# Routed experts: the split of h into two 16-bit halves is made in token layout, and eight 16-bit transposes stand between the next tile's gate and up

## The chip, the cores and the metric

The kernel runs on one core of a Trainium2 chip. The metric is the device time of one execution in microseconds (us); lower is better. The kernel is one program for two whole layers, each a cross-attention and a feed-forward part. The change touches one stage, the routed experts of the first layer's feed-forward part.

## The reference, cut to what matters

4096 tokens (16 x 256) of 256 features go through eight experts, of which each token takes two. An expert is a gated product: silu of one product times a second product gives h, and a third product brings h back to 256 features.

```python
# DIM = 256, INTER = 512, E = 8, TOPK = 2
def _mlp(x, w1, w2, w3):
    h = jax.nn.silu(x @ w1.T) * (x @ w3.T)
    return h @ w2.T
...
for e in range(E):
    y = y + _mlp(xt, w1[e], w2[e], w3[e]) * combine[:, e:e + 1]
z = _mlp(xt, sw1, sw2, sw3)
return (y + z).reshape(shape)
```

The other parts of the reference (two attentions, the routing, the shared expert, a quantized feed-forward part in the second layer) are computed by code that the change leaves alone.

## The kernel before

Tokens are handled in tiles of 128, one token to a partition. The routed stage (`mlp_phase`, whose tiles carry the prefix `me_` in the profile) has 72 slot tiles: every slot holds a token that goes to the tile's one expert. Which expert it is stands in a table (`ETAB`), which TensorE's sequencer reads into a register twice a tile, once for gate and up and once for down (`expert`, `value_load`); the weights' addresses are worked out from it.

Numbers keep 32-bit precision by halves: a value x is split into a 16-bit high part and a 16-bit rest, and a product is the sum of three 16-bit products, high x high, high x low, low x high (`three_products`, line 99). A weight product wants its left operand with features on the partitions, so h, which comes out with tokens on the partitions (token layout), has to be transposed before down. TensorE transposes 128x128 blocks by a product with the identity (`ident` in 32 bits, `ident16` in 16), and h has FK = 4 such blocks.

A tile's steps and their engines:

- POOL gathers the tile's rows, four tiles ahead (me_xg); TensorE transposes them (me_pX, four 16-bit blocks), VectorE copies them out of PSUM (me_xt).
- TensorE: gate (me_pG, six products of 512 columns) and up (me_pU, six more).
- ScalarE: silu of gate (me_SG). VectorE: h = silu x up (me_h, 32 bits, token layout).
- TensorE: four 32-bit transposes of h (me_pH, line 1933).
- ScalarE: copy of me_pH to 16 bits, the high half (me_hh). VectorE: me_pH minus me_hh, the low half (me_hl).
- TensorE: down (me_pY, twelve products of 256 columns). VectorE: copy to me_yb, which SP stores.

Each engine has its own instruction stream, written out by hand in program order, and waits by counters (`wait`). The stream is a loop of four tiles (`steps_of`) with a first tile ahead of it and three tiles behind it. TensorE's step for tile st is, in this order: transposes of the rows of st+1, gate of st, up of st, down of st-1, transposes of h of st. The down of a tile therefore comes one tile later than its gate, and the transposes of h stand behind the down of the tile before. ScalarE's loop is cut into pieces by casts of the next layer's weights (xw_XW, line 1953), eight in all.

Of the kernel before, what the change touches and what calls it, by code (L numbers as in the profile page):

```python
# [7 lines left out]
F16 = mybir.dt.float16  # L8
# [4 lines left out]
ALU = mybir.AluOpType  # L13
# [3 lines left out]
P = 128  # L17
# [1790 lines left out]
def mlp_phase(nc, ctx, tag, n, W1, W3, W2, consts, routed, ahead):  # L1808
# [3 lines left out]
    ident, ident16, gates = consts[0], consts[1], consts[7]  # L1812
    s = Scope(nc, ctx, tag)
    SG, h = s.sb("SG", [P, F0]), s.sb("h", [P, F0])
    hh, hl = s.sb("hh", [P, FK, P], F16), s.sb("hl", [P, FK, P], F16)
    pG, pU, pH = s.ps("pG", [P, F0]), s.ps("pU", [P, F0]), s.ps("pH", [P, FK * P])
    pY = s.ps("pY", [P, D])
    gate_full, up_full = s.counter("gate_full", 1), s.counter("up_full", 1)
    silu_ready, h_ready = s.counter("silu_ready", 1), s.counter("h_ready", 1)
    ht_full, hh_ready, hl_ready = s.counter("ht_full", 1), s.counter("hh_ready", 1), s.counter("hl_ready", 1)  # L1820
    y_full, y_out = s.counter("y_full", 1), s.counter("y_out", 1)
    if routed:
        IDS, ETAB, rows_d, y_d = routed
# [26 lines left out]
    with nc.Block() as block:  # L1850
# [36 lines left out]
        @block.tensor  # L1887
        def _(pe):
            def xt_transposes(st, q, it):

                gathered[q].wait(pe, it, 16)
                xt_ready.wait(pe, st, 0)
                for part in range(2):
                    for kt in range(KD):
                        last = nc.tensor.transpose(pX[:, part, kt, :], xg[q][:, part, kt * P:(kt + 1) * P], ident16[:])
                last.then_inc(xt_full.sem, 1)

            def expert(st):

                if not routed:  # L1900
                    return bass.ds(NE, 1)
                return bass.ds(pe.value_load(ETAB[0:1, bass.ds(st, 1)], min_val=0, max_val=NE - 1), 1)

            def down(st):
                e = expert(st)
                hl_ready.wait(pe, st, 1)
                y_out.wait(pe, st, 0)
                three_products(nc, pY[:], lambda k: hh[:, k, :], lambda k: hl[:, k, :],
                               lambda k: W2[0][:, e, k, :].rearrange("p a n -> p (a n)"),
                               lambda k: W2[1][:, e, k, :].rearrange("p a n -> p (a n)"), FK).then_inc(y_full.sem, 1)  # L1910

            def step(st, q, turn, first, last_one):
                if routed:
                    if first:
                        xt_transposes(0, 0, 0)
                    if not last_one:
                        xt_transposes(st + 1, (q + 1) % 4, turn(1))
                    xt_ready.wait(pe, st, 1)
                    src = xt[q % 2]
                    ah, al = (lambda kt: src[:, 0, kt, :]), (lambda kt: src[:, 1, kt, :])  # L1920
                else:
                    ah, al = (lambda kt: XT[:, 0, kt, bass.ts(st, P)]), (lambda kt: XT[:, 1, kt, bass.ts(st, P)])
                e = expert(st)
                for out, W, full, free in ((pG, W1, gate_full, silu_ready), (pU, W3, up_full, h_ready)):
                    free.wait(pe, st, 0)
                    three_products(nc, out[:], ah, al, lambda kt: W[0][:, e, kt, :].rearrange("p a n -> p (a n)"),
                                   lambda kt: W[1][:, e, kt, :].rearrange("p a n -> p (a n)"), KD).then_inc(full.sem, 1)
                if not first:
                    down(st - 1)
                h_ready.wait(pe, st, 1)  # L1930
                hl_ready.wait(pe, st, 0)
                for k in range(FK):
                    last = nc.tensor.transpose(pH[:, k * P:(k + 1) * P], h[:, k * P:(k + 1) * P], ident[:])  # L1933
                last.then_inc(ht_full.sem, 1)
                if last_one:
                    down(st)
            steps_of(pe, n, step)

        @block.scalar
        def _(act):  # L1940
            def step(st, q, turn, first, last_one):
                gate_full.wait(act, st, 1)
                h_ready.wait(act, st, 0)
                nc.scalar.activation(SG[:], pG[:], ACT.Silu).then_inc(silu_ready.sem, 1)  # L1944
                ht_full.wait(act, st, 1)
                nc.scalar.activation(hh[:].rearrange("p k t -> p (k t)"), pH[:], ACT.Copy).then_inc(hh_ready.sem, 1)  # L1946

            def next_high(j):
                if j >= 1 and j + 1 < AHEAD:
# [21 lines left out]
        def _(dve):  # L1971
# [9 lines left out]
            def step(st, q, turn, first, last_one):  # L1981
# [5 lines left out]
                        xt_copy(st + 1, q + 1)  # L1987
                up_full.wait(dve, st, 1)
                silu_ready.wait(dve, st, 1)
                ht_full.wait(dve, st, 0)  # L1990
                nc.vector.tensor_tensor(h[:], SG[:], pU[:], ALU.mult).then_inc(h_ready.sem, 1)  # L1991
                if not first:
                    result(st - 1, (q - 1) % 4, turn(-1))
                hh_ready.wait(dve, st, 1)
                nc.vector.tensor_tensor(hl[:].rearrange("p k t -> p (k t)"), pH[:], hh[:].rearrange("p k t -> p (k t)"),
                                        ALU.subtract).then_inc(hl_ready.sem, 1)
                if last_one:
                    result(st, q, turn(0))
            steps_of(dve, n, step)
# [534 lines left out]
```

## Time and profile before

| | us |
|---|---|
| median of three runs (2151.29 to 2160.69) | 2159.74 |
| the profiled execution, its own time | 2166.03 |
| its span, first to last instruction | 2164.3 |
| routed experts, from the first transposes to the last copy | about 346 (783 to 1129) |

An arrow in brackets says how long the engine sat idle before an instruction and what ended it; "issue" is idle time with no wait that the profile shows. Durations overlap where an engine is pipelined: a matmul's record is longer than its distance to the next.

### The profile page before, as it was taken

What the parts mean: (1) busy time and instruction counts of PE and PEld (TensorE: products, weight loads), DVE (VectorE), ACT (ScalarE), POOL (GpSimd) and SP (SyncE); (2) the same over time, 40 slices, a digit from 0 to 9 for tenths busy, and PEclk for the clock granted to TensorE, in tenths of its full rate; (3) what the DMA queues carried; (4) which work ended last, traced back from release to release, by engine and by line L of the source; (5) the groups of instructions that cost most, each with busy time, mean ns of one, the idle gap of its engine ahead of it and who ended that gap; (6) DMA issues with size and microseconds to landing.
All of it is one profiled execution on the core that took longest, in us unless ns stands there. A gap on an engine that the chain in (4) does not pass through costs nothing. (4 is left out here: it accounts for less than half of the span.)

```text
span 2164.3 us, 45798 instructions
## 1 busy us (share of the span) xinstructions
PE 1746.6 (81%) x14366; PEld 1163.8 (54%) x14375; DVE 1404.5 (65%) x2930; ACT 1114.8 (52%) x2576; POOL 1031.8 (48%) x1543
## 2 busy tenths in 40 slices
PE   0588888885268879999985999999999999995456
PEld 0344444442235546666654776777776766774223
DVE  4356666674975434444434787877787778877773
ACT  1256666664632212222222666666666666667668
POOL 1555555550825832323315666666556666652003
PEclk9689999998579989999997999999999999998798
DMA  3000000000810011222213233233232332221002
GB/s 104 14 7 11 10 10 10 14 1 25 267 50 1 1 52 53 78 66 70 70 39 93 72 74 76 71 77 76 72 75 68 75 78 73 69 50 41 1 0 78
DMA packets 89344, 117.59 MB, mean 54 GB/s; under 512 B 16520, under 2 KB 58768, under 8 KB 89232
## 3 DMA queue, kind: packets, MB, share of 16 engines
q1 hardware_dynamic: 76176, 90.08, 15.5%
q0 software_dynamic: 6528, 17.83, 3.0%
q10 hardware_dynamic: 6528, 8.39, 1.2%
q8 instruction: 45, 0.74, 0.1%
q14 instruction: 67, 0.55, 0.1%
HBM read 56.36 MB, written 17.83 MB: 34 GB/s over the span
## 5 line engine op out<-in xcount | busy, mean ns | idle before, releaser
L1069 POOL TENSOR_SCALAR a_P<-a_P,a_RS 128x256 f32<-128x256 f32 x512 | 256.1, 500 | 235.2 <-DVE a_RS L1351 205.9
L1238 ACT ACTIVATE a_P<-a_pS,a_NM 128x256 f32<-128x256 f32 x512 | 238.3, 472 | 199.5 <-DVE a_NM L1347 195.7
L815 DVE TENSOR_REDUCE a_M<-a_pS 128x2 f32<-128x512 f32 x256 | 164.6, 685 | 143.3 <-PE a_pS L626 142.6
L1247 ACT ACTIVATE a_PH<-a_pT 128x512 f16<-128x512 f32 x256 | 154.4, 603 | 78.8 <-PE a_pT L1163 69.7
L1347 DVE TENSOR_REDUCE a_NM<-a_pS 128x2 f32<-128x512 f32 x256 | 174.7, 682 | 26.7 <-PE a_pS L1155 21.2
L1357 DVE TENSOR_TENSOR a_PL<-a_pT,a_PH 128x512 f16<-128x512 f32 x256 | 172.4, 674 | 15.3 <-ACT a_PH L1247 15.3
L754 ACT ACTIVATE a_PT<-a_pT 128x512 f32<-128x512 f32 x256 | 139.1, 598 | 73.2 <-PE a_pT L645 73.0
L1163 PE MATMUL a_pT<-g_ident,a_P 128*128 128x128 f32 x1024 | 155.3, 275 | 21.1 <-POOL a_P L1069 21.1
L1163 PEld LDWEIGHTS a_pT<-g_ident,a_P 128*128 128x128 f32 x1024 | 119.9, 141 | 39.1 <-POOL a_P L1069 19.7
L1946 ACT ACTIVATE me_hh<-me_pH 128x512 f16<-128x512 f32 x72 | 43.0, 597 | 175.7 <-PE me_pH L1933 175.7
L99 PE MATMUL a_pF<-a_ch,xw_XW 128*128 128x256 f16 x512 | 102.9, 285 | 32.3 <-DVE a_VL L1339 29.3
L1154 PE MATMUL a_pS<-a_KD,a_QS 128*128 128x256 f16 x512 | 126.4, 274 | 0.0
L1155 PE MATMUL a_pS<-a_KZ,a_QS 128*128 128x256 f16 x512 | 126.3, 274 | 0.0
L1991 DVE TENSOR_TENSOR me_h<-me_SG,me_pU 128x512 f32<-128x512 f32 x72 | 49.5, 687 | 98.4 <-PE me_pU L99 98.4
L99 PE MATMUL me_pG<-mo_w1h,me_xt 128*128 x288 | 98.6, 383 | 6.9 <-issue 6.9
L1238 ACT ACTIVATION_READ_ACCUMULATOR a_P<-a_pS,a_NM 128x1 f32 x512 | 102.6, 200 | 0.0
L99 PE MATMUL a_pF<-a_xh,xw_XW 128*128 128x256 f16 x512 | 99.1, 273 | 2.2 <-DVE a_k L1324 1.1
L1151 PE MATMUL a_pS<-a_maskq,g_identb 128*128 128x512 bf16 x256 | 97.9, 382 | 2.4 <-DMA a_QS<-a_QN 1.8
L99 PE MATMUL me_pU<-mo_w3h,me_xt 128*128 x288 | 98.4, 383 | 0.0
L1188 PE MATMUL a_pG<-xw_XW,a_oh 128*128 128x256 f16 x512 | 91.8, 274 | 6.2 <-DVE a_proj L1366 5.3
L1862 POOL DMA_INDIRECT me_xg<-rows,me_idx x72 | 70.4, 978 | 54.8 <-POOL me_idx L1859 52.6
L1944 ACT ACTIVATE me_SG<-me_pG 128x512 f32<-128x512 f32 x72 | 43.0, 597 | 88.3 <-PE me_pG L99 88.3
(440 smaller groups left out, 5253.8 us busy)
## 6 DMA issues: line engine op xcount, KB each, us to landing
a_KD<-a_KN SPq DMA_DIRECT2D x128, 128.0 KB, 2.3
a_QS<-a_QN SPq DMA_DIRECT2D x128, 128.0 KB, 2.3
mr_stage<-mw SPq DMA_DIRECT2D x24, 512.0 KB, 4.7
ys<-me_yb SPq DMA_DIRECT2D x72, 128.0 KB, 1.7
a_ctxin<-ctxT SPq DMA_DIRECT2D x32, 256.0 KB, 2.7
a_KZ<-a_KN SPq DMA_DIRECT2D x64, 128.0 KB, 2.3
g_X<-x SPq DMA_DIRECT2D x1, 4096.0 KB, 15.1
rows<-mr_row ACTq DMA_DIRECT2D x32, 128.0 KB, 3.7
```

The lines of the kernel that those rows point to most:

```text
L99: last = nc.tensor.matmul(out, a(kt), b(kt), start=(n == 0), stop=(n == 3 * chunks - 1))
L754: nc.scalar.activation(PT[(2 * p2 + a) % 8][:], pT[a][:], ACT.Exp, scale=float(dh) ** -0.5).then_inc(p_ready.sem, 1)
L815: nc.vector.reduce_max(M[:, :, a, p2], pS[a][:], AX.X).then_inc(s_max.sem, 1)
L1069: last = nc.gpsimd.tensor_scalar(P32[u % 4][:, a, :], P32[u % 4][:, a, :], RS[u % 4][:, a:a + 1], LIFT, ALU.mult, ALU.mult)
L1151: nc.tensor.matmul(out[:], identb[:], maskq[par][:, j:j + 1, :].broadcast_to([P, 2, S]), start=True, stop=False)
L1154: nc.tensor.matmul(out[:, a, :], q, KD2[par][a][:, p2, :], start=False, stop=False)
L1155: last = nc.tensor.matmul(out[:, a, :], q, KZ[par][a][:, p2, :], start=False, stop=(a == 1))
L1163: last = nc.tensor.transpose(pT[u % 2][:, a, kt, :], P32[u % 4][:, a, kt * P:(kt + 1) * P], ident[:])
L1238: last = nc.scalar.activation(P32[u % 4][:, a, :], pS[u % 2][:, a, :], ACT.Exp, bias=NM[u % 4][:, a:a + 1], accum_out=SM[u % 4][:, a:a + 1])
L1247: nc.scalar.activation(PH[p2 % 2][:, :, :, j * P:(j + 1) * P].rearrange("p a k q -> p (a k) q"), pT[u % 2][:].rearrange("p a k q -> p (a k ...
L1347: nc.vector.tensor_reduce(NM[u % 4][:], pS[u % 2][:], AX.X, ALU.max, negate=True).then_inc(s_max.sem, 1)
L1357: nc.vector.tensor_tensor(PL[p2 % 2][:, :, :, j * P:(j + 1) * P].rearrange(f), pT[u % 2][:].rearrange(f), PH[p2 % 2][:, :, :, j * P:(j + 1 ...
```

## The change

h is split before it is transposed. ScalarE casts h to its high half in token layout (`th`), VectorE subtracts it from h (`tl`), TensorE transposes both in 16 bits, eight blocks in place of four, into two PSUM tiles (`pH` for the high half, `pL` for the low). VectorE copies the high one out (`hh`), ScalarE the low one (`hl`). The transposes move as well: those of tile st-1 stand between gate and up of tile st. The streams of TensorE, ScalarE and VectorE are written in a new order for that.

```diff
+    th, tl = s.sb("th", [P, F0], F16), s.sb("tl", [P, F0], F16)
...
-    pG, pU, pH = s.ps("pG", [P, F0]), s.ps("pU", [P, F0]), s.ps("pH", [P, FK * P])
+    pG, pU = s.ps("pG", [P, F0]), s.ps("pU", [P, F0])
+    pH, pL = s.ps("pH", [P, FK, P], F16), s.ps("pL", [P, FK, P], F16)
...
+            def turned(st):
+                for bank, part, split, copied, full in ((pH, th, th_ready, hh_ready, high_full), (pL, tl, tl_ready, hl_ready, low_full)):
+                    split.wait(pe, st, 1)
+                    copied.wait(pe, st, 0)
+                    for k in range(FK):
+                        last = nc.tensor.transpose(bank[:, k, :], part[:, k * P:(k + 1) * P], ident16[:])
+                    last.then_inc(full.sem, 1)
+
             def down(st):
                 e = expert(st)
+                hh_ready.wait(pe, st, 1)
                 hl_ready.wait(pe, st, 1)
                 y_out.wait(pe, st, 0)
...
                 for out, W, full, free in ((pG, W1, gate_full, silu_ready), (pU, W3, up_full, h_ready)):
+                    if out is pU and not first:
+                        turned(st - 1)
                     free.wait(pe, st, 0)
...
                 if not first:
                     down(st - 1)
-                h_ready.wait(pe, st, 1)
-                hl_ready.wait(pe, st, 0)
-                for k in range(FK):
-                    last = nc.tensor.transpose(pH[:, k * P:(k + 1) * P], h[:, k * P:(k + 1) * P], ident[:])
-                last.then_inc(ht_full.sem, 1)
                 if last_one:
+                    turned(st)
                     down(st)
...
+            def copy_low(st):
+                low_full.wait(act, st, 1)
+                y_full.wait(act, st, 0)
+                nc.scalar.activation(hl[:], pL[:], ACT.Copy).then_inc(hl_ready.sem, 1)
+
             def step(st, q, turn, first, last_one):
                 gate_full.wait(act, st, 1)
                 h_ready.wait(act, st, 0)
                 nc.scalar.activation(SG[:], pG[:], ACT.Silu).then_inc(silu_ready.sem, 1)
-                ht_full.wait(act, st, 1)
-                nc.scalar.activation(hh[:].rearrange("p k t -> p (k t)"), pH[:], ACT.Copy).then_inc(hh_ready.sem, 1)
+                if not first:
+                    copy_low(st - 1)
+                h_ready.wait(act, st, 1)
+                high_full.wait(act, st, 0)
+                nc.scalar.activation(th[:], h[:], ACT.Copy).then_inc(th_ready.sem, 1)
+                if last_one:
+                    copy_low(st)
...
-                ht_full.wait(dve, st, 0)
+                th_ready.wait(dve, st, 0)
                 nc.vector.tensor_tensor(h[:], SG[:], pU[:], ALU.mult).then_inc(h_ready.sem, 1)
+                th_ready.wait(dve, st, 1)
+                low_full.wait(dve, st, 0)
+                nc.vector.tensor_tensor(tl[:], h[:], th[:], ALU.subtract).then_inc(tl_ready.sem, 1)
                 if not first:
                     result(st - 1, (q - 1) % 4, turn(-1))
-                hh_ready.wait(dve, st, 1)
-                nc.vector.tensor_tensor(hl[:].rearrange("p k t -> p (k t)"), pH[:], hh[:].rearrange("p k t -> p (k t)"),
-                                        ALU.subtract).then_inc(hl_ready.sem, 1)
+                high_full.wait(dve, st, 1)
+                nc.vector.tensor_copy(hh[:], pH[:]).then_inc(hh_ready.sem, 1)
```

On TensorE, between gate and up of a tile inside the loop (a piece of the difference; L99 is `three_products`, REGISTER_ALU a step of the sequencer that works out a weight address):

```order
 L99 MATMUL me_pG<-mo_w1l,me_xt 128x512
 L99 MATMUL me_pG<-mo_w1h,me_xt 128x512
+L1913 MATMUL me_pH<-g_ident,me_th 128x128 x4
+L1913 MATMUL me_pL<-g_ident,me_tl 128x128 x4
 L99 REGISTER_ALU
 L99 MATMUL me_pU<-mo_w3h,me_xt 128x512
```

The eight transposes of the tile before stand here now. On TensorE at the end of a tile's step, between the last product of down and the next tile (TENSOR_LOAD is the read of the expert's table):

```order
 L99 MATMUL me_pY<-mo_w2l,me_hh 128x256
 L99 MATMUL me_pY<-mo_w2h,me_hl 128x256
-L1933 MATMUL me_pH<-g_ident,me_h 128x128 x4
 L35 ISA
 L35 REGISTER_ALU
-L1895 MATMUL me_pX<-g_ident,me_xg 128x128 x4
-L1902 ISA
-L1902 TENSOR_LOAD mo_ETAB
-L1902 ISA x2
+L1899 MATMUL me_pX<-g_ident,me_xg 128x128 x4
+L1906 ISA
+L1906 TENSOR_LOAD mo_ETAB
```

The four transposes of h, and with them the wait for h, are gone from here; the rest only has new line numbers. On ScalarE, two tiles inside the loop, before:

```order
L1944 ACTIVATE me_SG<-me_pG 128x512
L1946 ACTIVATE me_hh<-me_pH 128x512
L35 REGISTER_ALU
L1944 ACTIVATE me_SG<-me_pG 128x512
L1946 ACTIVATE me_hh<-me_pH 128x512
```

and now:

```order
L1960 ACTIVATE me_SG<-me_pG 128x512
L1955 ACTIVATE me_hl<-me_pL 128x512
L1965 ACTIVATE me_th<-me_h 128x512
L35 REGISTER_ALU
L1960 ACTIVATE me_SG<-me_pG 128x512
L1955 ACTIVATE me_hl<-me_pL 128x512
```

The copy me_hl of the tile before follows directly on silu, and the cast me_th of the tile itself comes third.

## Rows read from the trace of the kernel before

**Rows 1.** The page: span and instructions of the profiled execution

```profile
span 2164.3 us, 45798 instructions
```

**Rows 2.** Stretches: from:to and length, busy per engine, PEclk, DMA share, GB/s

```profile
783.00:792.00 9.00, 7.15 (x28) 2.95 (x26) 1.53 (x3) 0.69 (x2) 4.45 (x7) 0.59 0.25 72
792.00:1100.00 308.00, 301.44 (x2088) 200.01 (x2087) 139.30 (x262) 86.25 (x139) 89.89 (x135) 1.00 0.21 64
```

**Rows 3.** Groups, 800 to 1110 us: busy us, mean ns | idle before, releaser

```profile
L1991 DVE TENSOR_TENSOR me_h<-me_SG,me_pU 128x512 f32<-128x512 f32 x66 | 45.4, 687 | 86.6 <-PE me_pU L99 86.6
...
L1946 ACT ACTIVATE me_hh<-me_pH 128x512 f16<-128x512 f32 x66 | 39.4, 597 | 160.1 <-PE me_pH L1933 160.1
...
L99 PEld LDWEIGHTS me_pG<-mo_w1h,me_xt 128*128 128x128 f16 x264 | 25.7, 97 | 29.4 <-issue 8.8
```

**Rows 4.** Timeline of PE, one tile: start, length in us, instruction and count

```profile
955.15 0.27 PE L99 MATMUL me_pY<-mo_w2h,me_hh 128*128 x1
...
956.46 0.60 PE L1933 MATMUL me_pH<-g_ident,me_h 128*128 128x128 f32 x4
...
956.89 0.39 PE L1895 MATMUL me_pX<-g_ident,me_xg 128*128 128x128 f16 x4
...
957.12 0.38 PE L99 MATMUL me_pG<-mo_w1h,me_xt 128*128 x1
...
959.71 0.27 PE L99 MATMUL me_pY<-mo_w2h,me_hh 128*128 x1
```

**Rows 5.** The same timeline, VectorE and ScalarE

```profile
955.35 0.69 DVE L1991 TENSOR_TENSOR me_h<-me_SG,me_pU 128x512 f32<-128x512 f32 x1 [1.22 <-PE me_pU L99]
...
958.61 0.60 ACT L1944 ACTIVATE me_SG<-me_pG 128x512 f32<-128x512 f32 x1 [0.92 <-PE me_pG L99]
...
959.91 0.69 DVE L1991 TENSOR_TENSOR me_h<-me_SG,me_pU 128x512 f32<-128x512 f32 x1 [1.16 <-PE me_pU L99]
```

**Rows 6.** Timeline of PEld: gate's first load in a tile, and after a jump

```profile
957.09 0.10 PEld L99 LDWEIGHTS me_pG<-mo_w1h,me_xt 128*128 128x128 f16 x1
...
962.23 0.10 PEld L99 LDWEIGHTS me_pG<-mo_w1h,me_xt 128*128 128x128 f16 x1 [0.56 <-issue]
```

**Rows 7.** TensorE's sequencer by line: ns min/median/max, first and last start

```profile
L35 PEldq ALU_OP  x1: 32/32/32, 956.1 to 956.1; - x1
...
L35 PEldq EVENT_SEMAPHORE  x2: 51/51/51, 958.8 to 959.9; - x2
...
L99 PEldq FUSED_REGOPS  x4: 46/46/46, 958.9 to 959.7; - x4
```

**Rows 8.** Groups of the whole span, the nearest to the added operations

```profile
L2203 ACT ACTIVATE f_WU<-fa_pW 128x512 bf16<-128x512 bf16 x1 | 0.6, 583 | 0.0
...
L273 ACT ACTIVATE a_wkh<-w_stage 128x512 f16<-128x512 f32 x1 | 0.6, 630 | 0.1
...
L1776 DVE TENSOR_TENSOR ms_hl<-ms_h,ms_hh 128x512 f16<-128x512 f32 x32 | 22.6, 707 | 14.4 <-ACT ms_hh L1642 14.2
...
L1974 DVE COPY me_xt<-me_pX 128x512 f16<-128x512 f16 x72 | 29.8, 414 | 7.3 <-PE me_pX L1895 7.3
```

**Rows 9.** Timeline of ACT in the first attention: two copies from PSUM

```profile
163.59 0.60 ACT L718 ACTIVATE a_kraw<-a_pF 128x512 f32<-128x512 f32 x1 [0.78 <-PE a_pF L543]
164.09 0.59 ACT L722 ACTIVATE a_xh<-a_pF 128x512 f16<-128x512 f32 x1
```

**Rows 10.** Timeline of PE after the stage's first tile

```profile
791.22 0.66 PE L1933 MATMUL me_pH<-g_ident,me_h 128*128 128x128 f32 x4 [0.78 <-DVE me_h L1991]
...
792.52 0.39 PE L99 MATMUL me_pG<-mo_w1h,me_xt 128*128 x1 [0.42 <-issue]
```

**Rows 11.** The last tile: VectorE's me_hl, and the sequencer's first step of down

```profile
1126.68 0.69 DVE L1995 TENSOR_TENSOR me_hl<-me_pH,me_hh 128x512 f16<-128x512 f32 x1 [0.64 <-ACT me_hh L1946]
...
L99 PEldq FUSED_REGOPS  x1: 46/46/46, 1127.4 to 1127.4; - x1
```

**Rows 12.** Timeline of PE in the stage's first tile

```profile
788.10 0.63 PE L99 MATMUL me_pU<-mo_w3l,me_xt 128*128 x1
```

More of the change, by code:

```diff
@@ L1819, in mlp_phase @@
     silu_ready, h_ready = s.counter("silu_ready", 1), s.counter("h_ready", 1)
-    ht_full, hh_ready, hl_ready = s.counter("ht_full", 1), s.counter("hh_ready", 1), s.counter("hl_ready", 1)
+    th_ready, tl_ready = s.counter("th_ready", 1), s.counter("tl_ready", 1)
+    high_full, low_full = s.counter("high_full", 1), s.counter("low_full", 1)
+    hh_ready, hl_ready = s.counter("hh_ready", 1), s.counter("hl_ready", 1)
     y_full, y_out = s.counter("y_full", 1), s.counter("y_out", 1)
```

## The prediction

> **What bounds the kernel now.** I read the page's head first: the profiled execution took 2166.03 us, with a span of 2164.3 us [rows 1]; the median of the three runs is 2159.74 us, 6.3 below it. The change touches one stage, the routed experts: 72 tiles between 783 and 1130 us. The table by stretches comes next. From 792 to 1100 us TensorE is busy 301.4 of 308 us at a granted clock of 1.00 [rows 2], so the stage hangs on TensorE or on what feeds it. The groups by line show 66 products h in 310 us, that is 4.70 us a tile [rows 3]. The timeline of TensorE shows what a tile is made of [rows 4]: gate and up 2.59 us (957.12 to 959.71), down 1.31 (955.15 to 956.46), the four 32-bit transposes 0.43 (956.46 to 956.89), the four 16-bit ones of the next rows 0.23 (956.89 to 957.12); 4.56 us without a gap. The difference to 4.70 is the "issue" idle before the first gate load, 8.8 us in 16 places [rows 3]: once in four tiles, after the loop's jump.
>
> So a second limit lies close under the first: TensorE's **sequencer**, which issues in order and stands still at a wait. Its rows [rows 7] show it passing the wait for h at 956.1, right after h ends at 955.35 + 0.69 = 956.04 [rows 5]; the first gate load starts at 957.09 [rows 6]. That is 1.05 us from h to gate in which it issues transposes and reads the tile's expert from a table. At the loop's end it is 962.23 - (959.91 + 0.69) = 1.63 us [rows 5, 6], 0.58 more, and that is the gap. From gate to h: h starts 959.91 - 957.12 = 2.79 after the gate [rows 4, 5]. The chain gate, up, h, sequencer, gate is thus 2.79 + 0.69 + 1.05 + 0.03 = 4.56 us (0.03 from load to matmul: 957.09 to 957.12). It is as long as TensorE's own work; in three tiles of four neither waits for the other.
>
> **The change part by part.**
>
> *Work on TensorE.* Four 32-bit transposes, 0.109 us apart (0.43 / 4), become eight 16-bit ones. Their nearest row is the four 16-bit ones of the gathered rows, 0.23 / 4 = 0.057 each [rows 4]: eight take 0.45, so a tile's work becomes 4.58 us. This is 0.02 a tile, 1.5 us in all; a gain is excluded unless 16-bit transposes run faster than these.
>
> *The casts and copies.* ScalarE loses the copy me_hh (0.60, [rows 3]) and gains the cast me_th and the copy me_hl; VectorE loses a subtraction and gains me_tl and the copy me_hh. Nearest rows [rows 8]: me_th as a cast from SBUF, 0.63; me_tl as ms_hl, 0.71; me_hh as me_xt, 0.41; me_hl as f_WU, 0.58. me_th ends 0.03 + 0.63 after h, me_tl 0.03 + 0.71 later, 1.40 after h; the transposes are due only after the next gate (h ends at 956.04, the gate ends near 958.41, half way in the 2.59). They lie 1 us behind their operands: hidden. me_hh is copied while up runs: hidden too. The order on VectorE puts me_tl ahead of the result's copy and me_hh, and me_tl waits for ScalarE; queued behind it are the store's tile me_yb and the next rows' copy me_xt, each wanted only a tile later.
>
> *The wait that moves.* Before, the sequencer stood at h, after it had issued down; then only transposes and the table read lay between it and the gate. Now it stands at me_hl, ahead of down, and all of down must be issued before the next gate. This path sets the pace, and I price it from the first gate matmul:
> - gate to silu: 958.61 - 957.12 = 1.49 [rows 4, 5];
> - me_hl is behind silu on ScalarE. Back to back, such operations start 164.09 - 163.59 = 0.50 apart [rows 9]; the low transposes end about 1.29 + 0.45 + 0.2 = 1.94 after the gate (0.2: the record of the last one, 0.39 - 3 x 0.057, [rows 4]), just before that. me_hl starts at 1.98;
> - its length 0.58 to 0.59 [rows 8]: 2.57;
> - me_hl to the first issue of down: 0.04 where the wait sits on that instruction (1126.68 + 0.69 = 1127.37 to 1127.4, [rows 11]), up to 0.15 where it is an instruction of its own, as there are three waits now. I take 0.10, since a wait by itself and the next issue are 0.1 apart (958.8, 958.9, [rows 7]);
> - issuing down: from 958.9 to the next wait at 959.9 [rows 7], 1.0 to a tenth; I take 0.97 within 0.9 to 1.05;
> - from there to the gate load, with the jump's register step, gather wait, 16-bit transposes and table read: 956.1 to 957.09, 0.99 [rows 6, 7]; to the matmul 0.03.
>
> Sum 2.57 + 0.10 + 0.97 + 0.99 + 0.03 = 4.66 us, 0.08 more than TensorE's 4.58. The loop's jump still lies on this path: plus 0.58 each fourth tile, 0.145 a tile. That gives 4.80 against 4.70: 0.105 x 70 tiles = **+7.3 us**. Bounds of the chain: with 0.04, 0.9 and 0.58 it is 4.54, under TensorE's work, and only the jump remains (5.12 each fourth tile, mean 4.71: +1 us); with the wait at 0.15 and issue at 1.05 it is 4.79 (+16 us).
>
> *Start and end.* Tile 0 no longer makes TensorE wait for its h and the issue after it: 0.78 + 0.42 [rows 10], **-1.2 us**; the first gate afterwards may run at the lower clock, so 0 to -1.2. At the end the last tile has three steps after h (me_th, me_tl, me_hl: 0.63 + 0.71 + 0.59, two releases) where it had two behind a down that covered part: **+0.2 us**.
>
> Sum: 7.3 - 1.2 + 0.2 = +6.3 us, 0.3%: the profile of after near 2172 us, the median near **2166 us**.
>
> **The rivals.**
>
> *A, slower.* me_hl does not start 0.50 behind silu but only when silu's record is over: 1.49 + 0.60 + 0.04 = 2.13 in place of 1.98. Each 0.01 us in this chain costs 0.7 us; 0.15 cost 10 us: 2176 us. It decides from 0.06 us on, where +4.2 us carry the forecast past +0.5%. Against it: pairs of copies out of PSUM overlap in the trace [rows 9]; for it: me_hl has two waits and a register step in front. Chance 0.17.
>
> *B, TensorE alone.* The issue is quicker than priced and the chain hides under 4.58 us, except at the jump: +1 us, less 1.0 at start and end, 2160 us. For it: my times of the sequencer are read to a tenth. Chance 0.18.
>
> *C, faster.* The waits before down do not hold the sequencer, which then runs a down ahead and takes the jump and the table read behind matmuls: 4.58 a tile, -0.12 x 70 - 1 = -9.4 us, 2150 us. Against it: today's sequencer rows stop exactly at h [rows 5, 7]. Chance 0.06.
>
> *D, the clock.* A granted clock that falls where more of the work is transposes. Today it stays at 1.00 over 66 tiles with 8 transposes each [rows 2, 3]; after there are 12. At the start the clock was lower (mean 0.59 from 783 to 792 us, [rows 2]) and a matmul's record was 0.63 against 0.38 us [rows 4, 12]; 4.58 us of work would become 7.6 or more, 3 us x 70 = +210 us, 2370 us. Chance 0.01. The Trainium skill, "TensorE: Matmul & The Clock Gate", Part 4, states that transposes do not count as activity for the clock as matmuls do; by that rule the change takes the stage nearer to the lower clock, while the trace so far shows no fall with them.
>
> **How the numbers follow.** Forecast 0.58, A 0.17, B 0.18, C 0.06, D 0.01. The predicted time is the forecast's, 2166 us. The forecast's own spread by its bounds is 2160 to 2173, A adds some us above 2176, B lies at 2160; the runs shown differ by 9 us (2151.29 to 2160.69), so the median itself is known to a few us. The range 2153 to 2180 leaves out C, D and the tails. Changes under 0.5% (10.8 us) can hardly be told from none: that bound lies at 2149 and 2170.5. Slower by more: most of A, 0.15, a tenth of the forecast, 0.06, D: 0.22. Faster by more: half of C and the noise, 0.04. Within: 0.74.
>
> **What would show it.** In the trace of after: eight 16-bit transposes about 0.45 us long right behind gate, without idle time before them; a small idle of TensorE before the first gate matmul in every tile, named "issue", about 0.08 us, and near 0.65 at the jump; me_hl starting about 0.5 after silu; the mean distance of two me_h near 4.80 us. A mean of 4.70 or less says B or C; 4.9 or more with me_hl late says A. Wrong altogether would be idle time of TensorE that waits for me_th or me_tl, a longer record of me_hl than 0.6, or a granted clock under 1.00 between 800 and 1100 us.

## The result, and the profile after

The changed kernel takes 2170.53 us (median of six runs, 2168.22 to 2173.14) against 2158.80 for the kernel before on the same chip (six runs, 2149.71 to 2160.69). The ratio is 1.0043, 95% interval 1.0023 to 1.0064: slower by 0.4%, which is 2158.80 x 0.0043 = 9.3 us. The two medians by themselves lie 11.7 us apart (a ratio of 1.0054, inside that interval). The forecast of 2166 us was 4.5 us too low, and the time lies within its range. One execution of the experiment e1 below (4400.51 us) and one of e8 (2564.38 us) took far longer than the eleven others of each, and no ratio takes them in.

The profiled execution of after took 2172.79 us, 6.8 more than that of before; the spans differ by 6.7. Its span (before: [rows 1]), from the page:

```profile
span 2171.0 us, 46809 instructions
```

The routed stage, from its first transposes to its last copy, takes 354.58 us (779.67 to 1134.26) instead of 346.60 (782.85 to 1129.45): **+8.0 us**. Up to the first me_SG it is alike (5.03 and 5.07 us). The difference has three parts, read at the starts of me_SG: the first two tiles 9.64 us in place of 10.67, -1.0; the next 69 tiles 332.87 in place of 324.43, 4.824 us each in place of 4.702, +8.4; from the last silu to the last copy 7.05 in place of 6.45, +0.6. What lies outside the stage differs by 6.7 - 8.0 = -1.3 us between these two executions, in code that is the same.

The stretch that answers to [rows 2]: from:to and length, busy per engine, PEclk, DMA share, GB/s.

```profile
792.00:1100.00 308.00, 299.43 (x2293) 196.26 (x2291) 158.25 (x318) 116.90 (x200) 93.89 (x130) 1.00 0.20 64
```

TensorE is busy 2.0 us less of the same 308, at the same clock: it waits more. The groups that answer to [rows 3], 800 to 1110 us: busy us, mean ns | idle before, releaser.

```profile
L99 PE MATMUL me_pG<-mo_w1h,me_xt 128*128 x256 | 87.1, 381 | 8.3 <-issue 8.1
...
L2012 DVE TENSOR_TENSOR me_h<-me_SG,me_pU 128x512 f32<-128x512 f32 x64 | 44.0, 687 | 46.5 <-PE me_pU L99 46.5
...
L1955 ACT ACTIVATE me_hl<-me_pL 128x512 f16<-128x512 f16 x65 | 38.5, 592 | 0.0
...
L99 PEld LDWEIGHTS me_pG<-mo_w1h,me_xt 128*128 128x128 f16 x256 | 24.9, 97 | 34.4 <-issue 14.6
```

In the same 310 us there are 64 products h where there were 66, and the "issue" idle before gate's load is 14.6 us where it was 8.8. One tile of the timeline, the array first (answers to [rows 4]); the last row is the gate after a jump.

```profile
956.76 0.39 PE L1899 MATMUL me_pX<-g_ident,me_xg 128*128 128x128 f16 x4
...
957.07 0.39 PE L99 MATMUL me_pG<-mo_w1h,me_xt 128*128 x1
...
958.37 0.39 PE L1913 MATMUL me_pH<-g_ident,me_th 128*128 128x128 f16 x4
...
958.60 0.39 PE L1913 MATMUL me_pL<-g_ident,me_tl 128*128 128x128 f16 x4
...
958.82 0.38 PE L99 MATMUL me_pU<-mo_w3h,me_xt 128*128 x1
...
961.43 0.39 PE L1899 MATMUL me_pX<-g_ident,me_xg 128*128 128x128 f16 x4
...
962.33 0.39 PE L99 MATMUL me_pG<-mo_w1h,me_xt 128*128 x1 [0.52 <-issue]
```

The eight transposes take 958.82 - 958.37 = 0.45 us, with no idle time before them. From the transposes of the next rows to gate it is now 957.07 - 956.76 = 0.31 us, where it was 0.23 [rows 4]: 0.08 in which TensorE has nothing to do, though the row shows no bracket, because the record of the transposes (0.39) reaches beyond it. At the jump it is 962.33 - 961.43 = 0.90. Over the tiles 4 to 67 this distance is 0.29, 0.35 and 0.38 us on average at the three places of the loop without a jump, and 0.89 behind the jump.

The chain that makes this gap begins with two rows of ScalarE (answer to [rows 5]):

```profile
958.57 0.60 ACT L1960 ACTIVATE me_SG<-me_pG 128x512 f32<-128x512 f32 x1 [1.57 <-PE me_pG L99]
...
959.07 0.59 ACT L1955 ACTIVATE me_hl<-me_pL 128x512 f16<-128x512 f16 x1
```

The sequencer's rows by line (answer to [rows 7]), duration in ns as min/median/max, first and last start:

```profile
L35 PEldq EVENT_SEMAPHORE  x1: 789/789/789, 958.9 to 958.9; - x1
...
L99 PEldq FUSED_REGOPS  x4: 46/46/46, 959.8 to 960.5; - x4
...
L1801 PEldq ALU_OP  x1: 32/32/32, 960.7 to 960.7; - x1
...
L1801 PEldq COMPARE_BRANCH  x1: 208/208/208, 960.8 to 960.8; - x1
```

The sequencer comes to its wait at 958.9 and stands there 0.789 us, until me_hl is done at 959.07 + 0.59 = 959.66. Then come the address steps of down (959.8 to 960.6), the jump (960.7) and the next tile's table read, and gate starts at 962.33.

### The profile page after: what moved, and what is told of

It reads as the page before. It is cut to its first block and busy times, and to the rows that moved or that the text cites. A ratio compares the mean times of both kernels' runs of the same rounds, so it can differ in the third digit from the quotient of the medians.

```text
span 2171.0 us, 46809 instructions
## 1 busy us (share of the span) xinstructions
PE 1751.1 (81%) x14654; PEld 1164.4 (54%) x14663; DVE 1427.3 (66%) x3002; ACT 1152.3 (53%) x2648; POOL 1037.1 (48%) x1543
## 3 DMA queue, kind: packets, MB, share of 16 engines
q8 instruction: 91, 1.49, 0.3%
## 5 line engine op out<-in xcount | busy, mean ns | idle before, releaser
L1357 DVE TENSOR_TENSOR a_PL<-a_pT,a_PH 128x512 f16<-128x512 f32 x256 | 172.4, 673 | 12.4 <-ACT a_PH L1247 12.3
L1163 PEld LDWEIGHTS a_pT<-g_ident,a_P 128*128 128x128 f32 x1024 | 120.3, 141 | 44.0 <-POOL a_P L1069 19.6
L99 PE MATMUL a_pF<-a_ch,xw_XW 128*128 128x256 f16 x512 | 99.3, 278 | 29.8 <-DVE a_VL L1339 26.0
L99 PE MATMUL me_pG<-mo_w1h,me_xt 128*128 x288 | 99.0, 385 | 9.1 <-issue 8.7
L99 PE MATMUL a_pF<-a_xh,xw_XW 128*128 128x256 f16 x512 | 99.1, 273 | 2.2 <-DVE a_k L1324 1.1
L99 PE MATMUL me_pU<-mo_w3h,me_xt 128*128 x288 | 98.4, 383 | 0.0
L1965 ACT ACTIVATE me_th<-me_h 128x512 f16<-128x512 f32 x72 | 45.3, 630 | 98.9 <-DVE me_h L2012 98.9
L1331 DVE SCALAR_TENSOR_TENSOR a_QN<-a_pF,a_bqk,a_QN 128x256 f16<-128x256 f32 x128 | 56.0, 479 | 48.0 <-ACT a_QN L1221 48.0
```

Source lines behind the costliest of these rows:

```text
L99: last = nc.tensor.matmul(out, a(kt), b(kt), start=(n == 0), stop=(n == 3 * chunks - 1))
L1163: last = nc.tensor.transpose(pT[u % 2][:, a, kt, :], P32[u % 4][:, a, kt * P:(kt + 1) * P], ident[:])
L1357: nc.vector.tensor_tensor(PL[p2 % 2][:, :, :, j * P:(j + 1) * P].rearrange(f), pT[u % 2][:].rearrange(f), PH[p2 % 2][:, :, :, j * P:(j + 1 ...
```

## The experiments

"Distance" is the mean distance of two me_SG over the tiles 2 to 71, worked out from their starts in the trace. Ratios are against runs of the kernel before on the same chip, with the 95% interval.

| kernel | distance, us | stage, us | ratio to before |
|---|---|---|---|
| before | 4.702 | 346.60 | 1 |
| after | 4.824 | 354.58 | 1.0043 (1.0023 to 1.0064) |
| e1, after with the read ahead | 4.568 | 334.73 | 0.9952 (0.9934 to 0.9969) |
| e2, before with the read ahead | 4.557 | 334.15 | 0.9937 (0.9917 to 0.9957) |
| e9, after with both reads kept, ahead | 4.606 | 338.08 | 0.9972 (0.9951 to 0.9993) |
| e10, after with unchecked reads | 4.652 | 342.14 | 0.9974 (0.9949 to 0.9999) |
| e4, after with one read more | 5.477 | 400.11 | 1.0245 (1.0214 to 1.0277) |
| e8, products of the low half last | 4.610 | 338.98 | 0.9973 (0.9955 to 0.9992) |
| e3, low half copied by VectorE | 4.719 | 347.28 | 1.0006 (0.9989 to 1.0023) |
| e7, wait for the low half first | 4.762 | 349.11 | one run, 2167.86 us |
| e5, the new place alone | 5.483 | 400.18 | one run, 2213.41 us |
| e6, the split alone | 6.070 | 445.86 | one run, 2271.57 us |

The theory is that of the prediction: the chain silu, me_hl, address steps of down, table read, gate sets the pace. Its rivals: TensorE's own work (B), the late start of me_hl (A), or the amount of the sequencer's work wherever it stands.

**e1 and e2: the table read taken out of the chain.** The next tile's expert is read behind up, ahead of down's waits, into one of four registers; down uses it again. e2 is the same edit on the kernel before.

```diff
-            def expert(st):
...
-                return bass.ds(pe.value_load(ETAB[0:1, bass.ds(st, 1)], min_val=0, max_val=NE - 1), 1)
+            held = [pe.alloc_register(f"expert{i}") for i in range(4)]
+            def read_expert(st, q):
+                pe.reg_load(held[q % 4], ETAB[0:1, bass.ds(st, 1)])
+            def expert(q):
+                return bass.ds(pe.snap(held[q % 4], min_val=0, max_val=NE - 1), 1)
...
+                if not last_one:
+                    read_expert(st + 1, q + 1)
                 if not first:
-                    down(st - 1)
+                    down(st - 1, q - 1)
```

> The changed kernel, with one edit on TensorE's sequencer: the expert of the next tile is read from the table ahead of the wait for me_hl, into a register that gate and down both use, so that one read a tile is left and none stands between down's issue and the next gate. Theory (the chain gate, silu, me_hl, issue of down, table read, gate sets the pace; a tile takes 4.82 us on average in the trace of the changed kernel, 4.60 to 4.76 inside the loop and 5.27 to 5.34 after its jump): the chain loses about 0.7 us and falls under TensorE's own 4.58 us everywhere, the jump included; the distance of two me_SG is 4.58 in every tile, the idle time of TensorE named issue goes from 8.1 us between 800 and 1110 us to under 1, and 69 x 0.24 = 17 us go: 2154 us, a ratio to before near 0.998. Rival (the extra time is work of the casts and copies, or transposes that keep TensorE longer): the table read lay beside other work, nothing moves, 4.82 a tile and 2170 us.

> The kernel before with the same edit and nothing else: the next tile's expert is read ahead of down into a register. Theory: in the kernel before, the chain through h and the table read is as long as TensorE's work (4.56 us) and longer by 0.58 after the jump; without the read it falls under it in every tile, all tiles take 4.56 in place of 4.70 on average, 69 x 0.14 = 10 us less: 2149 us, ratio 0.9955; the issue idle of 8.8 us between 800 and 1110 us is gone. Rival (the gap after the jump is the jump itself, fetching code, and not the sum of what the sequencer does): the gap stays near 0.5 us each fourth tile and the time falls by 1 us at most.

Both came out as the theory said: 4.568 and 4.557 us a tile. From after to e1 the ratio falls by 0.0091, 19.6 us, and the stage by 354.58 - 334.73 = 19.85, which is more than the 17 expected: up to the third silu the stage is shorter too (12.46 us against 14.67). The stretch 800 to 1100 us in e1, columns as above:

```profile
800.00:1100.00 300.00, 300.00 (x2365) 198.06 (x2364) 163.64 (x328) 119.85 (x204) 95.41 (x132) 1.00 0.22 67
```

And gate's group in e1:

```profile
L99 PE MATMUL me_pG<-mo_w1h,me_xt 128*128 x268 | 90.7, 379 | 0.0
```

A short gap would not show in these rows, so here are the transposes of the next rows and the gate behind a jump in e1:

```profile
965.75 0.39 PE L1899 MATMUL me_pX<-g_ident,me_xg 128*128 128x128 f16 x4
965.97 0.38 PE L99 MATMUL me_pG<-mo_w1h,me_xt 128*128 x1
```

They are 0.22 us apart, as they are at all four places of the loop on average in e1 and in e2. No idle time is left, at the jump neither, so TensorE's work is 4.57 us a tile after the change and 4.56 before it. The change in itself costs 0.011 x 70 = 0.8 us; the rest of the 8.4 us over the tiles 2 to 71 is the chain. The gap that the kernel before had at each jump goes the same way (4.702 to 4.557), so it came from the same sum and not from the jump alone.

**e9, e10 and e4: is it the place of the read, or its amount?** e1 moved the read, dropped one of the two and dropped the range checks. e9 keeps both reads with their checks and only moves gate's; e10 keeps both places and drops the checks; e4 adds a third checked read ahead of gate.

```diff
# e9
+            def read_ahead(st, q):
+                pe.reg_mov(held[q % 4], pe.value_load(ETAB[0:1, bass.ds(st, 1)], min_val=0, max_val=NE - 1))
...
-                e = expert(st)
...
+                if not last_one:
+                    read_ahead(st + 1, q + 1)
                 if not first:
                     down(st - 1)
# e10
...
-                return bass.ds(pe.value_load(ETAB[0:1, bass.ds(st, 1)], min_val=0, max_val=NE - 1), 1)
+                pe.reg_load(held[which], ETAB[0:1, bass.ds(st, 1)])
+                return bass.ds(pe.snap(held[which], min_val=0, max_val=NE - 1), 1)
# e4
-                e = expert(st)
-                for out, W, full, free in ((pG, W1, gate_full, silu_ready), (pU, W3, up_full, h_ready)):
+                e_gate = expert(st)
+                e_up = expert(st)
+                for out, W, full, free, e in ((pG, W1, gate_full, silu_ready, e_gate), (pU, W3, up_full, h_ready, e_up)):
```

> The changed kernel, with both table reads of a tile and their range checks kept, but the read for the next tile's gate stands ahead of down's waits and its result is copied to a held register. It separates the place of the read from the number of reads: the earlier run with the read ahead also dropped one of the two reads and its checks. Theory, the place counts: the 0.78 us of the read leave the stretch from me_hl to the next gate, which falls from 4.82 us a tile to about 4.05, and at the jump from 5.35 to about 4.57. TensorE's own 4.57 us a tile decide; in front of the waits there is room (the sequencer arrives at the wait for me_hl 0.79 us before it is over), to within 0.1 us, so up to 0.1 at the jump: 4.57 to 4.60 us a tile, about 2153 us, idle time named issue near 0. Rival, the amount of the sequencer's work counts, not its place: nothing is removed and a register step is added, so 4.82 us a tile or more, 2170 us or more.

> The changed kernel, with both table reads in their places, but without the steps that check the range of what was read. The read and its checks take 0.78 us in the trace, of them the read itself about 0.31. Theory, the steps between me_hl and the next gate set the pace: 0.47 us leave that stretch, which in three tiles of four falls under TensorE's 4.57 us, and at the jump from 5.35 to about 4.88: mean 4.65 us a tile, 12 us less than the changed kernel, about 2158 us, and idle time named issue once in four tiles only. Rival, the read waits for its data and the checks hide behind something else: 4.82 us a tile, 2170 us.

> The changed kernel with one more read of the same table entry ahead of gate: gate uses the first, up the second. Theory: a read and its checks take 0.78 us of the sequencer (from 956.18 to 956.97 us in the trace of the changed kernel), all of it in the chain that sets the pace; every tile takes 0.78 more, 5.60 on average, 70 x 0.78 = 55 us more than the changed kernel: 2225 us. Rival (the sequencer runs ahead of TensorE far enough to hide a read): under 5 us.

e9: 4.606 us a tile, just over the 4.57 to 4.60 expected, with more sequencer work than after has. The place decides, not the amount; the amount tells a little: the second read now ends after me_hl in some tiles (in one, its check at 963.99, me_hl at 963.81), and the tile at the jump takes 4.68 us from gate to gate against 4.57 in e1.

e10: 4.652, as expected, but by two errors that all but cancel. The tile at the jump was put at 5.35 - 0.47 = 4.88 us. But 5.35 is the distance of two silus in after, and the two gates are 5.250 apart; without the checks they are 4.907 apart, 0.34 less and not 0.47, of which 0.30 in the stretch from down's steps to gate. The ratio of e10 is lower than the expected time would give (2158 / 2158.80 = 0.9996, at the interval's upper end), but the stage's 354.58 - 342.14 = 12.4 us agree with the 12 forecast.

e4: 0.65 us more in every tile. That is less than the 0.78 put into the forecast, and the rows say why. First one whole read in after, ahead of the gate at 957.07, in 0.78 us from its address step (956.18) to gate's first step (956.97):

```profile
L1906 PEldq FUSED_REGOPS  x2: 42/96/151, 956.2 to 956.7; - x2
L1906 PEldq TENSOR_LOAD <-mo_ETAB x1: 311/311/311, 956.3 to 956.3; - x1
L1906 PEldq SEQ_ASSERT  x1: 18/18/18, 956.9 to 956.9; - x1
```

The sequencer in e4, 958.2 to 959.6 us, the two reads ahead of one gate:

```profile
L1906 PEldq FUSED_REGOPS  x3: 46/151/151, 958.2 to 959.3; - x3
L1906 PEldq TENSOR_LOAD <-mo_ETAB x2: 296/300/303, 958.3 to 959.0; - x2
L1906 PEldq SEQ_ASSERT  x2: 18/18/18, 958.9 to 959.5; - x2
```

The array at that gate:

```profile
959.84 0.39 PE L99 MATMUL me_pG<-mo_w1h,me_xt 128*128 x1 [1.15 <-issue]
```

There are two reads and two checks, but one address step ahead of them (three FUSED_REGOPS, one of 46 ns and two of 151). The two loads start 0.65 us apart (958.30 and 958.95), and behind the jump TensorE stands idle for 1.15 us where it was 0.52.

**e8: the low half wanted later.** Down's eight products of the high half come first, then the wait for me_hl, then the four of the low half.

```diff
-                hl_ready.wait(pe, st, 1)
                 y_out.wait(pe, st, 0)
...
+                for k in range(FK):
+                    for part in range(2):
+                        nc.tensor.matmul(pY[:], hh[:, k, :], w(part, k), start=(k == 0 and part == 0), stop=False)
+                hl_ready.wait(pe, st, 1)
+                for k in range(FK):
+                    last = nc.tensor.matmul(pY[:], hl[:, k, :], w(0, k), start=False, stop=(k == FK - 1))
...
```

> The changed kernel with the twelve products of down in another order: the eight that need only me_hh first, then the wait for me_hl, then the four that need it. The same products, the table read where it was. Theory: behind the wait for me_hl only four products are left to issue, whose weight addresses are already worked out, so of the 0.97 us of issue about 0.1 stay in the chain; with the wait riding on the first of them (0.04) the chain is 2.57 + 0.04 + 0.1 + 0.99 + 0.03 = 3.7 us and 4.3 after the jump, both under TensorE's 4.57: 4.57 a tile throughout, no issue idle between 800 and 1110 us, 17 us less than the changed kernel: 2154 us, ratio near 0.996. Rival (only the table read mattered, since that is what stood out in the trace with its 0.3 us): the read is still in the chain, so the time stays near 2168 us.

4.610 us a tile: the chain is cut at another link, the table read untouched, and three tiles of four run at TensorE's 4.57 to 4.58. The jump still shows: from gate to gate that tile takes 4.75 us on average, where the expectation had put its chain at 4.3. This makes 0.18 x 17 loops = 3.0 of the 4.25 us by which the stage is longer than in e1. The expectation had followed me_hl alone. All eight address steps of down now stand behind the wait for me_hh, and the chain through me_hh sets this tile: gate to me_hh 1.719 us, me_hh 0.424, its end to down's first step 0.040, the steps 0.992, from there to gate 1.573, sum 4.748 (means over 16 tiles). So the edit takes out of the chain the 0.44 us by which me_hh ends ahead of me_hl and 0.06 of the release, and not the 0.87 us of address steps that were expected to go. One such tile in e8, me_hh on VectorE and down's steps on the sequencer:

```profile
989.93 0.42 DVE L2023 COPY me_hh<-me_pH 128x512 f16<-128x512 f16 x1 [0.64 <-PE me_pH L1913]
...
L1923 PEldq FUSED_REGOPS  x4: 46/46/46, 990.4 to 991.1; - x4
```

The array's rows at this jump:

```profile
992.56 0.39 PE L1899 MATMUL me_pX<-g_ident,me_xg 128*128 128x128 f16 x4
992.91 0.39 PE L99 MATMUL me_pG<-mo_w1h,me_xt 128*128 x1
```

0.35 us apart, against 0.90 in after and 0.23 without a gap.

**e3 and e7: one link shortened.** e3 has VectorE copy me_hl behind me_hh; e7 puts the wait for the low half ahead of the one for the high half.

```diff
# e3
-                if not first:
-                    copy_low(st - 1)
...
                 nc.vector.tensor_copy(hh[:], pH[:]).then_inc(hh_ready.sem, 1)
+                low_full.wait(dve, st, 1)
+                nc.vector.tensor_copy(hl[:], pL[:]).then_inc(hl_ready.sem, 1)
# e7
-                hh_ready.wait(pe, st, 1)
                 hl_ready.wait(pe, st, 1)
+                hh_ready.wait(pe, st, 1)
```

> The changed kernel with me_hl copied by VectorE, right behind me_hh, in place of ScalarE behind silu. Nothing else moves. Theory: me_hl ends about 2.49 us after the first gate matmul (me_hh starts 1.73 after it in the trace of the changed kernel, the next VectorE copy 0.34 later, 0.42 long) where it ended 2.58; the chain is 0.09 shorter, the tiles inside the loop go from 4.60 to 4.66 down to 4.58, the mean from 4.82 to about 4.75: 5 us less, 2165 us. Rival (TensorE waits for something else, the end of me_hl does not matter): 4.82 and 2170 us as before; a rival that puts the loss on VectorE's longer queue says slower, since VectorE gets a fifth operation more.

> The changed kernel with the first two waits ahead of down exchanged: me_hl's first, then me_hh's. Theory on the term of 0.10 us from me_hl to the first issue of down: the first wait in the text rides on the issuing step itself, the others are an instruction of their own; with me_hl's on the step the release takes 0.04 (as in the last tile of the kernel before) and the tiles inside the loop come down by 0.02 to 0.05 until TensorE's 4.58 stops them, 5.30 after the jump to 5.25; mean about 4.77. Rival (the release costs the same wherever the wait stands): unchanged 4.82.

The links by their starts and ends in the trace, each a mean over the 16 tiles of one place in the loop (tiles 4 to 67), in us:

| link | after, jump | after, 2nd | after, 3rd | after, 4th | e7, 4th | e4, 4th | e10, jump |
|---|---|---|---|---|---|---|---|
| gate to silu | 1.503 | 1.599 | 1.503 | 1.503 | 1.503 | 1.503 | 1.495 |
| silu to me_hl | 0.493 | 0.493 | 0.493 | 0.493 | 0.493 | 0.494 | 0.494 |
| me_hl | 0.592 | 0.592 | 0.592 | 0.592 | 0.592 | 0.592 | 0.591 |
| its end to down's first step | 0.098 | 0.098 | 0.098 | 0.106 | 0.038 | 0.098 | 0.098 |
| steps of down | 0.991 | 0.962 | 0.976 | 0.977 | 0.977 | 0.977 | 0.959 |
| from there to gate | 1.572 | 0.971 | 1.074 | 0.976 | 0.981 | 1.643 | 1.269 |
| sum | 5.250 | 4.716 | 4.737 | 4.647 | 4.583 | 5.307 | 4.907 |

e7 shortens one link by 0.06 us and the whole tile by as much; the others don't move. e3's me_hl takes 0.41 us on VectorE instead of 0.59, starting 0.57 behind silu, and at the jump its sum is 5.137, 0.11 less. In e7 the wait that is an instruction of its own ends at 958.95 in one tile, before me_hl does (959.34): it now waits for the high half, and the wait for me_hl sits on down's first step. Each of the two gives back what it takes out of its links and no more, so these six links are the chain.

**e5 and e6: each half of the change alone.** e5 keeps the 32-bit transposes and puts them between gate and up; e6 splits first, with the eight transposes at the old place behind down, and ScalarE copies me_hl in the tile that it belongs to.

```diff
# e5, against the kernel before
+            def turned(st):
+                h_ready.wait(pe, st, 1)
+                hl_ready.wait(pe, st, 0)
+                for k in range(FK):
+                    last = nc.tensor.transpose(pH[:, k * P:(k + 1) * P], h[:, k * P:(k + 1) * P], ident[:])
+                last.then_inc(ht_full.sem, 1)
...
+                    if out is pU and not first:
+                        turned(st - 1)
...
# e6, against after
-                    if out is pU and not first:
-                        turned(st - 1)
...
                     down(st - 1)
+                turned(st)
```

> The placement alone: four 32-bit transposes of h stand between the next tile's gate and up, me_hh and me_hl are made from PSUM as in the kernel before, one after the other. Theory: the chain is gate to silu 1.49, me_hh behind silu until 2.57, me_hl 0.03 + 0.69 later at 3.29, then release, issue of down, table read, gate as in the changed kernel, 2.07: 5.36 us a tile and 5.94 after the jump, 5.5 on average, near 2217 us; TensorE waits in every tile for about 0.8 us. Rival (the placement costs nothing and the loss of the changed kernel is that of its extra operations): 4.70 to 4.75, near 2162 us.

> The split alone: th and tl and the eight 16-bit transposes, but the transposes where they stood before, behind down of the tile before and ahead of the next gate. Theory: the chain is gate to h as before (2.79 + 0.69), then me_th and me_tl one after the other (0.66 + 0.72), 4.86, release 0.06, then the table read up to the gate, 0.99 + 0.03: 5.94 us a tile, 6.5 after the jump, 6.1 on average; 69 x 1.26 = 87 us more than the changed kernel, near 2257 us. Rival (down hides the two steps): 4.8, near 2170 us.

Neither is a gain by itself, by one run each, and both come out as expected: 5.483 and 6.070 us a tile, where 5.5 and 6.1 were put down. The array's groups in e5, 800 to 1110 us:

```profile
L99 PE MATMUL me_pG<-mo_w1h,me_xt 128*128 x224 | 76.2, 381 | 15.6 <-issue 13.4
L99 PE MATMUL me_pY<-mo_w2h,me_hh 128*128 x227 | 62.3, 275 | 15.7 <-DVE me_hl L1995 15.7
```

At the new place the 32-bit split has its copy and subtraction one after the other behind the transposes, and down waits for the second. In e6 the chain from h through cast, subtraction and transposes lies in front of the next gate:

```profile
L99 PE MATMUL me_pG<-mo_w1h,me_xt 128*128 x204 | 69.4, 381 | 22.6 <-issue 22.6
...
L1913 PE MATMUL me_pL<-g_ident,me_tl 128*128 128x128 f16 x204 | 20.2, 222 | 16.8 <-DVE me_tl L2010 16.8
```

The split and the move need each other: the place hides cast and subtraction behind a gate, and the split makes both copies behind the transposes short and independent.

## Why the prediction held, and where it was off

**The bound.** That a chain through TensorE's sequencer lies close under TensorE's own work, and that the change lengthens this chain: shown, by cuts at different links (e1 and e9, e8) that end at or near 4.57 us a tile, by e3 and e7, which give back what they take out, and by an addition (e4) that shows in every tile at its full length.

**The work on TensorE.** Forecast +0.02 us a tile; measured 0.011 between e1 and e2, where nothing else decides. Inside the loop the casts and copies cost nothing on the path, as forecast: the eight transposes stand behind their operands without idle time. At the stage's start they cost 0.5 us once (below).

**The chain's terms.** 1.49, 0.49, 0.59, 0.10, 0.97, 0.99 and 0.03 were forecast, sum 4.66 us; the fourth tile of the loop measures 1.503, 0.493, 0.592, 0.106, 0.977 and 0.976, sum 4.647. The last is 0.99 and 0.03 in one and was put 0.04 too high; the others were put a little too low. At the jump 4.66 + 0.58 = 5.24 was forecast and 5.25 measured. The release, put at 0.10 within 0.04 to 0.15, is 0.098; e7 shows the lower end, 0.037.

**The term that was too small** is the step from one tile's 4.66 to all of them. The sum was made for one tile and used for all three that have no jump, and two of these have a step more in the chain. In the third the sequencer has one more address step (FUSED_REGOPS, then ALU_OP, where the second and fourth have ALU_OP alone), 0.10 us:

```profile
L35 PEldq FUSED_REGOPS  x1: 46/46/46, 970.7 to 970.7; - x1
L35 PEldq ALU_OP  x1: 32/32/32, 970.8 to 970.8; - x1
```

In the second ScalarE starts silu 1.58 us behind gate in most loops (1.60 on average) rather than 1.50, with a register step of ScalarE's own sequencer, which carries the wait for gate, ahead of the silu (809.27, silu 809.35). So the four sums have a mean of (5.250 + 4.716 + 4.737 + 4.647) / 4 = 4.838 us where (5.24 + 3 x 4.66) / 4 = 4.805 was forecast; over the tiles 2 to 71, of which the last stand behind the loop and have no jump, the distance is 4.824: +8.4 in place of +7.3 us. Both steps left their mark in the trace of before, as small differences among the four tiles of the loop (5.20, 4.48, 4.62, 4.56 us between silus); the sum took over the jump's alone.

Two of the prediction's sums are off by hundredths: 1.49 + 0.50 is 1.99 and not 1.98, and the chain at its lower bound (1.98 + 0.58 + 0.04 + 0.9 + 0.99 + 0.03) is 4.52 and not 4.54. The first is worth 0.7 us, the second next to nothing, as TensorE's 4.58 decides there except at the jump.

**Start and end.** Forecast -1.2 within 0 to -1.2, measured -1.0, and it comes this near by luck. From the first silu to the second it is 4.26 us where it was 6.19: the waits of 0.78 and 0.42 are gone as forecast, and the four 32-bit transposes of the first tile have left this place too. From the second silu to the third it is 5.38 us where it was 4.48. The transposes of the low half wait there for me_tl, which the forecast had taken as hidden and had named as a sign of being wrong: they start 789.43 - 788.68 = 0.75 us behind those of the high half, where it is 0.23 without a wait (the bracket says 0.36, as the record before it overhangs). The next gate then starts 0.57 us behind the transposes of its rows (792.84 - 792.27), 0.34 of it idle. The rows of the eight transposes in after:

```profile
788.68 0.39 PE L1913 MATMUL me_pH<-g_ident,me_th 128*128 128x128 f16 x4
789.43 0.40 PE L1913 MATMUL me_pL<-g_ident,me_tl 128*128 128x128 f16 x4 [0.36 <-DVE me_tl L2015]
```

Inside the loop, 800 to 1110 us, no such wait shows. The end was forecast at +0.2 and measures +0.6. The steps behind h are not what was mis-sized: from the end of the last h to the first product of down it was 1127.51 - (1124.30 + 0.69) = 2.52 us and is 1132.31 - (1128.95 + 0.69) = 2.67, +0.15. The rows of ScalarE, VectorE and the array in the last tile, before:

```profile
1123.01 0.60 ACT L1944 ACTIVATE me_SG<-me_pG 128x512 f32<-128x512 f32 x1 [0.70 <-PE me_pG L99]
...
1124.30 0.69 DVE L1991 TENSOR_TENSOR me_h<-me_SG,me_pU 128x512 f32<-128x512 f32 x1 [1.27 <-PE me_pU L99]
...
1127.51 0.28 PE L99 MATMUL me_pY<-mo_w2h,me_hh 128*128 x1 [1.50 <-DVE me_hl L1995]
```

and after:

```profile
1127.21 0.60 ACT L1960 ACTIVATE me_SG<-me_pG 128x512 f32<-128x512 f32 x1 [1.31 <-PE me_pG L99]
...
1128.95 0.69 DVE L2012 TENSOR_TENSOR me_h<-me_SG,me_pU 128x512 f32<-128x512 f32 x1 [1.09 <-PE me_pU L99]
...
1132.31 0.28 PE L99 MATMUL me_pY<-mo_w2h,me_hh 128*128 x1 [0.83 <-ACT me_hl L1955]
```

The rest, 0.45, lies ahead of h: from silu to h it is 1128.95 - 1127.21 = 1.74 us where it was 1.29 (1123.01 to 1124.30), because up of the last tile now waits behind the eight transposes of the tile before. In the loop those 0.45 us are work that has merely moved; at the end they stand ahead of everything that is left, and the sum had no term for them.

**The rivals.** A is out: me_hl starts 0.493 behind silu in every place of the loop, under silu's 0.60. B is out for after, but it is what e1 and e9 come to. C is out: the sequencer stands 0.789 us at the wait. D is out: with 12 transposes beside 24 products a tile the granted clock between 792 and 1100 us stayed 1.00. The rule of the Trainium skill, "TensorE: Matmul & The Clock Gate", Part 4, that transposes do not count as busy for the clock in the same way as matmuls, is neither borne out nor refuted by this, since products stand beside the transposes in every tile.

**What the prediction wanted to see.** The 0.45 us of transposes, 0.5 behind silu and the clock were there. The idle of 0.08 us in every tile is there as a distance but not in a bracket, for the reason above; on average it is 0.07, 0.13 and 0.16 us at the three places without a jump (0.29, 0.35 and 0.38 against 0.22), and at the jump 0.67 (0.89 - 0.22) where 0.65 was forecast. The distance is 4.82 where 4.80 was.

## What to carry to other kernels

When an engine looks full, add up a second chain for its sequencer, from the wait at which it stands through every register step, table read and jump to the next issue, and do it for each tile of an unrolled loop, because they differ. A wait is cheapest behind all steps that don't need what it waits for: moving the next tile's table read ahead of it, as the only read and without its checks, took the changed kernel from 1.0043 to 0.9952 (0.9972 with both reads and their checks kept) and the kernel before to 0.9937. That is the lowest ratio here, though its interval overlaps that of e1. Then the change itself is worth almost nothing (0.8 us more), so what looked like its price was that of the place of a table read.

## What the runs showed of the hardware

TensorE's sequencer takes 0.96 to 0.99 us for the twelve products of down, of which each has a weight address from a register in eight steps, mostly 0.11 to 0.13 us from one to the next though a step's own record is 32 to 46 ns; the products themselves take 1.31 us on the array. A read of one table entry into a register takes 0.30 us by its record and 0.78 with its address step and range check (956.184 to 956.969); behind a wait, one read more costs 0.65 us a tile (e4), and leaving out the check shortens the stretch at the jump by 0.30 (e10). Of several waits in a row the last to end is cheaper where it sits on the next step itself (0.037 us to that step) than where it is an instruction of its own (0.098). And an idle of TensorE of up to about 0.16 us behind the four transposes of the next rows does not show in its rows, because their record (0.39) is that much longer than their distance to the next product (0.22 where there is no gap).
